# State-space stage of a decoder kernel: a loop in 28 coarse steps replaced by unrolled code in a finely listed order

### What does this kernel compute?

```python
zxbcdt = jnp.einsum('bld,de->ble', u, W_in)              # u = layernorm(x)
dt = jax.nn.softplus(dt_raw + dt_bias); A = -jnp.exp(A_log)
xBC_act = silu(conv_b + causal_conv4(xBC))                # then x, B, C are cut from it
h = dA[:, :, None, None] * h + (dt_t[:, :, None] * x_t)[..., None] * B_t[:, None, None, :]
y_t = jnp.einsum('bhpn,bn->bhp', h, C_t) + Dp[None, :, None] * x_t
y = layernorm(y) * ln_g + ln_b
y = sigmoid(einsum(y, gate_w) + gate_b) * y
return einsum(concatenate([silu(z0) * x0, y]), W_out)
```

### What was edited?

The four tile loops of the stage (GpSimd, ScalarE, TensorE, VectorE) are no longer hardware loops with 28 steps. They are unrolled over all 32 tiles by `weave`, with a list `AT` that gives each operation a place in a tile's course, and a distance of 200 places from a tile to the next; each engine issues its operations in the order of these places. All waits get constant values; `need_apart` and its extra increments fall away in these loops. Shared semaphores are split (one for each sub-tile or each tap of the convolution). A few joined steps become separate ones: the two differences, the two products with the mask, `xdt` and the `Dp` term, the parts of the reciprocal root. The statistics of y get a tile of their own (`sty`), and `bn_aggr` of the new x writes straight into `G.mv`, so that the copy that followed it is gone. The operations are otherwise the same, with the same shapes.

```diff
-    STEPS = 28
+    LAG = 200
+    AT = {"st0": 0, "z": 402, "thz": 425, "sz": 438, "x": 450, "st1": 453, "xbc": 466, "sk": 486, "pad": 489,
+          "h3": 514, "d0": 532, "ca0": 545, "dec0": 559, "cb0": 561, "ca1": 575, "cb1": 582, "d1": 586,
+          "cb2": 622, "ca2": 630, "dec1": 634, "thc": 643, "act": 664, "g": 682, "aT": 690, "gm": 697,
+          "xt": 706, "m0": 710, "xdt": 718, "m1": 721, "ydp": 739, "y0": 748, "y1": 763, "yd": 790, "bny": 811,
+          "agy": 849, "ym": 857, "yve": 861, "yr": 867, "ym2": 935, "yn": 942, "yT": 977, "ynT": 993,
+          "gate": 1018, "thg": 1057, "yg": 1075, "out": 1099, "add": 1139, "bn": 1160, "ag": 1171, "ve": 1179,
+          "rstd": 1184}
...
-        st, mvt = m.sb("st", [P, WAYS, SUBS, 6]), m.sb("mvt", [P, WAYS, SUBS, 2])
+        st, sty = m.sb("st", [P, WAYS, SUBS, 6]), m.sb("sty", [P, WAYS, SUBS, 6])
...
-            walk(pe, STEPS, step)
+            weave(LAG, AT, step)
...
-                if k == 2:
-                    for j in range(SUBS):
-                        ins = dve.tensor_tensor(mix[:, h, j, :, :], spread(upto[:, :], [P, H, SEQ]),
-                                                dta[:, bass.ds(t * SUBS + j, 1), :].rearrange("p o h -> p (o h)")
-                                                .unsqueeze(2).to_broadcast([P, H, SEQ]), ALU.mult)
-                    ins.then_inc(s_steps, 1)
+                for j in range(SUBS):
+                    if k == AT[f"st{j}"]:
+                        need(dve, s_y[j], t - WAYS + 1)
+                        dve.tensor_tensor(mix[:, h, j, :, :], spread(upto[:, :], [P, H, SEQ]),
+                                          dta[:, t * SUBS + j, :].unsqueeze(2).to_broadcast([P, H, SEQ]),
+                                          ALU.mult).then_inc(s_steps[j], 1)
...
-                if k == 24:
-                    stats_of_tile(dve, st[:, h, :, :], mvt[:, h, :, :], G.X, G.mv, t, s_add, s_stat, s_aggr, s_mv, PD)
-
-            walk(dve, STEPS, step)
+                if k == AT["bn"]:
+                    need(dve, s_add, t + 1)
+                    for j in range(SUBS):
+                        ins = dve.bn_stats(st[:, h, j, :], G.X[:, t * SUBS + j, :])
+                    ins.then_inc(s_stat, 1)
+                if k == AT["ag"]:
+                    need(dve, s_stat, t + 1)
+                    for j in range(SUBS):
+                        ins = dve.bn_aggr(G.mv[:, t * SUBS + j, :], st[:, h, j, :])
+                    ins.then_inc(s_mv, 1)
+
+            weave(LAG, AT, step)
```

More of the change, by code:

```diff
@@ L288, in ssd_phase @@
         s_xn, s_T, s_xnT, s_keep, s_dtm, s_rdt = (m.sem(n) for n in ("xn", "T", "xnT", "keep", "dtm", "rdt"))
+        s_ym2, s_ydp = m.sem("ym2"), m.sem("ydp")
         s_soft, s_edt, s_ldt, s_dt = (m.sem(n) for n in ("soft", "edt", "ldt", "dt"))
         s_z, s_x, s_thz, s_sz, s_skip = (m.sem(n) for n in ("z", "x", "thz", "sz", "skip"))
-        s_xbc, s_pad, s_conv, s_thc, s_act = (m.sem(n) for n in ("xbc", "pad", "conv", "thc", "act"))
+        s_xbc, s_pad, s_h3, s_thc, s_act = (m.sem(n) for n in ("xbc", "pad", "h3", "thc", "act"))
+        s_conv = [[m.sem(f"conv{c}{n}") for n in range(3)] for c in range(2)]
         s_aT, s_xt, s_g, s_gm, s_xdt = (m.sem(n) for n in ("aT", "xt", "g", "gm", "xdt"))
-        s_steps, s_diff, s_decay, s_mix, s_y = (m.sem(n) for n in ("steps", "diff", "decay", "mix", "y"))
+        s_steps, s_diff, s_decay, s_mix = ([m.sem(f"{n}{j}") for j in range(SUBS)] for n in ("steps", "diff", "decay", "mix"))
+        s_y = [m.sem(f"y{j}") for j in range(SUBS)]
         s_yd, s_ys, s_ya, s_yve, s_yr, s_ym, s_yn, s_yT = (m.sem(n) for n in
@@ L296, in ssd_phase @@
         s_ynT, s_gate, s_thg, s_yg, s_out, s_add = (m.sem(n) for n in ("ynT", "gate", "thg", "yg", "out", "add"))
-        s_stat, s_aggr, s_mv = m.sem("stat"), m.sem("aggr"), m.sem("mv")
+        s_stat, s_mv = m.sem("stat"), m.sem("mv")
         NW = 12
@@ L316, in step @@
             def step(k, t, h):
-                if k == 9:
-                    need_apart(pool, s_xt, t + 1, G.passed_pool)
+                subs = slice(t * SUBS, t * SUBS + SUBS)
+                if k == AT["xdt"]:
+                    need(pool, s_xt, t + 1)
                     pool.tensor_tensor(xdt[:, h, :, :].rearrange("p j (q e) -> p (j q) e", q=H),
                                        xt[:, h, :, :].rearrange("p j (q e) -> p j q e", q=H),
-                                       dt[:, bass.ds(t * SUBS, SUBS), :].unsqueeze(3).to_broadcast([P, SUBS, H, HP]),
+                                       dt[:, subs, :].unsqueeze(3).to_broadcast([P, SUBS, H, HP]),
@@ L323, in step @@
                                        ALU.mult).then_inc(s_xdt, 1)
+                if k == AT["ydp"]:
+                    need(pool, s_xt, t + 1)
                     pool.tensor_tensor(y[:, h, :, :], xt[:, h, :, :], spread(dp[:, :], [P, SUBS, W]),
-                                       ALU.mult).then_inc(s_xdt, 1)
-                if k == 13:
-                    need_apart(pool, s_ya, t + 1, G.passed_pool)
+                                       ALU.mult).then_inc(s_ydp, 1)
+                if k == AT["yve"]:
+                    need(pool, s_ya, t + 1)
@@ L329, in step @@
                     pool.tensor_scalar(yve[:, h, :], ymv[:, h, :, 1], LN_EPS, None, ALU.add).then_inc(s_yve, 1)
+                if k == AT["yr"]:
                     need(pool, s_yve, t + 1)
                     pool.tensor_tensor(yr[:, h, :], yve[:, h, :], G.mhalf[:, 0:SUBS], ALU.pow).then_inc(s_yr, 1)
+                if k == AT["ym"]:
+                    need(pool, s_ya, t + 1)
                     pool.tensor_scalar(ym[:, h, :], ymv[:, h, :, 0], -1.0, None, ALU.mult).then_inc(s_ym, 1)
+                if k == AT["ym2"]:
@@ L333, in step @@
                     need(pool, s_yr, t + 1)
[L334 to L340, removed]
+                    need(pool, s_ym, t + 1)
+                    pool.tensor_tensor(ym[:, h, :], ym[:, h, :], yr[:, h, :], ALU.mult).then_inc(s_ym2, 1)
@@ L341, in _ @@
+                if k == AT["ve"]:
+                    need(pool, s_mv, t + 1)
+                    pool.tensor_tensor(G.var_eps[:, subs], G.mv[:, subs, 1], G.eps[:, 0:SUBS], ALU.add).then_inc(s_eps, 1)
+                if k == AT["rstd"]:
+                    need(pool, s_eps, t + 1)
+                    pool.tensor_tensor(G.rstd[:, subs], G.var_eps[:, subs], G.mhalf[:, 0:SUBS], ALU.pow).then_inc(s_rstd, 1)
+            weave(LAG, AT, step)
             pool.wait_ge(s_rstd, NTILE)
@@ L372, in _ @@
             act.activation(ldt[:, :, :], edt[:, :, :], ACT.Ln, bias=1.0).then_inc(s_ldt, 1)
[L374 to L378, removed]
             def step(k, t, h):
                 lo, hi = pb[h]
-                if k == 0:
+                if k == AT["thz"]:
                     need(act, s_z, t + 1)
                     act.activation(both(th[:, h, :, :]), flat(hi[:, :, :]), ACT.Tanh, scale=0.5).then_inc(s_thz, 1)
-                if k == 4:
+                if k == AT["pad"]:
                     need(act, s_xbc, t + 1)
                     act.activation(pad[:, h, :, :, :].rearrange("p c b s -> p (c b) s")[:, :, 3:],
-                                   hi[:, :, :].rearrange("p q (b s) -> p (q b) s", b=2), ACT.Copy)
+                                   hi[:, :, :].rearrange("p q (b s) -> p (q b) s", b=2), ACT.Copy).then_inc(s_pad, 1)
+                if k == AT["h3"]:
+                    need(act, s_xbc, t + 1)
                     for c in range(2):
@@ L392, in step @@
                                              scale=convh[:, c, 3:4], bias=convh_b[:, c:c + 1])
[L393 to L398, removed]
+                    ins.then_inc(s_h3, 1)
+                for j in range(SUBS):
+                    if k == AT[f"dec{j}"]:
+                        need(act, s_diff[j], t + 1)
+                        act.activation(mix[:, h, j, :, :].rearrange("p a b -> p (a b)"), flat(lo[:, :, :]),
+                                       ACT.Exp).then_inc(s_decay[j], 1)
+                if k == AT["thc"]:
+                    for c in range(2):
+                        need(act, s_conv[c][2], t + 1)
                     act.activation(both(th[:, h, :, :]), both(cv[:, h, :, :]), ACT.Tanh).then_inc(s_thc, 1)
-                if k == 9:
+                if k == AT["xt"]:
                     need(act, s_aT, t + 1)
@@ L403, in step @@
                                    ACT.Copy).then_inc(s_xt, 1)
-                if k == 16:
-                    need_apart(act, s_ym, 2 * t + 2, G.passed_act)
+                if k == AT["yn"]:
+                    need(act, s_ym2, t + 1)
                     for j in range(SUBS):
@@ L409, in step @@
                     ins.then_inc(s_yn, 1)
-                if k == 17:
+                if k == AT["ynT"]:
                     need(act, s_yT, t + 1)
@@ L415, in step @@
                     ins.then_inc(s_ynT, 1)
-                if k == 19:
+                if k == AT["thg"]:
```

(120 more changed lines are left out.)

### Where does the old version spend its time?

One profiled execution on the slowest core, in us unless ns is written; L12 is line 12 of the kernel. 1 busy time (PEld: TensorE's weight loads), 2 busy tenths in 40 slices (PEclk: granted clock), 3 DMA queues, 4 the chain that ended last, 5 costly groups with the idle time before them and its releaser, 6 DMA issues. The chain is left out here.

```text
span 1638.9 us, 32066 instructions
## 1 busy us (share of the span) xinstructions
PE 1256.9 (77%) x10835; PEld 962.7 (59%) x10843; DVE 1268.1 (77%) x3559; ACT 868.7 (53%) x1803; POOL 592.3 (36%) x790
## 2 busy tenths in 40 slices
PE   0879999999998699998568687857999999524423
PEld 0857767777776477775346465635777777412213
DVE  6568888888885399997445554538999999659986
ACT  0744554455553355553235253547999999453423
POOL 3014444444443355553000010135667676200013
PEclk9989999999998799997558777978999999856755
DMA  3100000000000100000400000000000000000002
GB/s 107 30 1 1 1 0 0 0 0 0 0 0 1 44 21 24 20 18 13 145 1 2 2 2 1 3 13 7 14 14 17 14 14 16 14 0 0 0 26 77
DMA packets 30220, 27.23 MB, mean 17 GB/s; under 512 B 3836, under 2 KB 27295, under 8 KB 30114
## 3 DMA queue, kind: packets, MB, share of 16 engines
q1 hardware_dynamic: 27728, 23.70, 4.9%
q10 hardware_dynamic: 2386, 2.15, 0.4%
HBM read 21.65 MB, written 4.19 MB: 16 GB/s over the span
## 5 line engine op out<-in xcount | busy, mean ns | idle before, releaser
L1000 POOL TENSOR_TENSOR g_var_eps<-g_mv,g_eps 128x8 f32<-128x8 f32 x8 | 1.6, 203 | 283.1 <-DVE g_mv L1251 283.1
L407 ACT ACTIVATE a_y<-a_y,a_ym,a_yr 128x224 f32<-128x224 f32 x64 | 33.2, 565 | 87.1 <-POOL a_ym L335 87.1
L399 ACT ACTIVATE a_th<-a_cv 128x512 f32<-128x512 f32 x32 | 20.2, 630 | 98.0 <-DVE a_cv L593 98.0
L498 PEld LDWEIGHTS a_p<-a_xdt,a_mix 64*64 64x64 f32 x2048 | 62.4, 135 | 15.7 <-issue 15.7
L1501 PE MATMUL d_p<-d_hc,e_gate_up 128*128 128x256 f32 x256 | 70.2, 397 | 1.8 <-ACT d_hc L1452 0.8
L1517 PE MATMUL d_p<-e_down,d_mm 128*128 128x128 f32 x512 | 70.4, 280 | 1.3 <-DVE d_mm L1601 1.3
L451 PE MATMUL a_p<-a_mix,a_after 128*128 128x512 f32 x128 | 70.7, 635 | 0.7 <-ACT a_mix L377 0.7
L320 POOL TENSOR_TENSOR a_xdt<-a_xt,a_edt 128x448 f32<-128x448 f32 x32 | 30.8, 961 | 110.1 <-ACT a_xt L402 109.5
L1508 PE MATMUL d_p<-d_hc,e_gate_up 128*128 128x256 f32 x256 | 69.4, 394 | 0.1
L593 DVE SCALAR_TENSOR_TENSOR a_cv<-a_pad,a_convh,a_th 128x256 f32<-128x256 f32 x128 | 59.0, 482 | 10.3 <-ACT a_th L391 8.0
L498 PE MATMUL a_p<-a_xdt,a_mix 64*64 64x28 f32 x2048 | 65.7, 217 | 1.0 <-issue 0.4
(11 more groups left out here) (292 smaller groups left out, 4356.7 us busy)
## 6 DMA issues: line engine op xcount, KB each, us to landing
b_ctxT<-in_ctxT SPq DMA_DIRECT2D x32, 128.0 KB, 2.0
c_f<-in_f SPq DMA_DIRECT2D x4, 1024.0 KB, 12.7
d_ctxT<-in_ctxT SPq DMA_DIRECT2D x32, 128.0 KB, 2.0
out_x<-g_X SPq DMA_DIRECT2D x16, 256.0 KB, 2.3
a_w_in<-in_w_in SPq DMA_DIRECT2D x1, 516.0 KB
c_result<-in_wvT ACTq DMA_DIRECT2D x1, 512.0 KB, 5.1
c_result<-in_wout ACTq DMA_DIRECT2D x1, 512.0 KB, 7.2
e_gate_up<-in_gate_up SPq DMA_DIRECT2D x1, 512.0 KB, 5.7
```

Of the source, the lines that this page charges most:

```text
L407: ins = act.activation(y[:, h, j, :], y[:, h, j, :], ACT.Identity, scale=yr[:, h, j:j + 1], bias=ym[:, h, j:j + 1])
L498: ins = pe.matmul(flat(lo[:, :, :])[rows, at:at + HP], mix[rows, h, j, q, :], xdt[rows, h, j, HP * q:HP * q + HP], start=True, stop=True)
```

### What were the times without the change?

| what | before |
|---|---|
| median of three runs | 1646.46 us (1639.92 to 1648.59) |
| the profiled execution's own time | 1640.73 us |
| its span in the profile | 1638.9 us |
| TensorE matmuls busy over the span (PE) | 77% |
| VectorE busy over the span (DVE) | 77% |
| ScalarE (ACT), GpSimd (POOL) | 53%, 36% |

### What was predicted before the run?

It took the order in which nearly full TensorE and VectorE meet as the bound: 13.04 us a tile falling to about 12.2 saves 0.8 us over about 30 tiles, 25 us, giving 1622 us, range 1604 to 1641.

### What happened to the run time?

Run time went down by 3.2%.

| | before | after |
|---|---|---|
| median | 1647.53 us (four runs, 1639.92 to 1650.05) | 1593.07 us (four runs, 1590.37 to 1595.88) |
| ratio after to before | | 0.9677, 95% interval 0.9641 to 0.9713 |
| span in the profile | 1638.9 us | 1591.1 us |
| from the first tile's z matmuls to the last tile's (31 steps) | 408.1 us, 13.16 a tile | 362.4 us, 11.69 a tile |
| from there to the stage's last matmul | 42.4 us | 34.4 us |

The kernel became 54 us faster by the medians. In the two traces the changed stage is 450.5 and 396.8 us long, 53.7 us apart: 45.7 lie in the steady part and 8.0 behind the last tile's first matmuls. (The spans differ by 47.8 us only, since the stages behind took some 5 us longer in this one profile; the untouched recurrence, from its first matmul to the first of the next stage, took 343.8 us before and 349.1 after.)

What follows compares the result with a forecast made beforehand.

Steps and rivals of the forecast that it cites:

- The two waits of TensorE: Tile loop: waits for normalised y and activated convolution, 13.4 and 12.1 us in 300, can go; 1.11 us a tile.
- The period: Tile loop: about 12.2 us a tile expected instead of 13.04, saving 0.8 us a tile, 25 us over about 30 tiles.
- the floor: TensorE's tile time without its two waits: 0.913 x 13.04, about 11.9 us.
- The copy of the statistics: VectorE in the tile loop: the copy goes, 10.5 us in 300, or 0.48 us a tile, with 3.3 us idle before it.
- Filling and draining: Start and end of the changed stage: stay as they are, since the chain through one tile is the same.

Runs made afterwards that it cites:

- the repaired chain of the old order: New code in the old order, with y's transposes and their copy at step 18 not 17, gate matmuls and tanh at 20 not 19; 1665.98 us.

### Why the prediction fell short

The forecast was 1622 us, at least 1604, and the kernel took 1593.1: the direction was right, and the gain of 25 us was a little under half of the 54.

**What the gain is.** The main cause is the finer order, which lets TensorE work without a stop in the middle of the stage: with the same new code in the old order the kernel took 1627.3 us, 34 us more than with the new one. The second cause is that the loop is written out. The old code in its old order, unrolled and otherwise unchanged, took 1623.3 us against 1646.2, which is 23 us less (15 to 28 by the interval of the ratio). The length of the stage in the traces divides the gain without the other stages' scatter of some 5 us: 450.5 us before, 444.3 unrolled with the spare increments kept, 431.8 unrolled without them, and 395.8 in the new order, with the copy of the statistics still there. So the loop itself was worth 6 us, the increments, each an instruction of its own behind its wait, 12.5 us (18 by the medians), and the order 36 us. Each length is from one trace. The split operations and finer semaphores came together with the new order; by themselves, in the old order, they gained nothing (435.6 us).

**The two waits of TensorE: right, but only one of them by the order.** The forecast took its gain from TensorE's waits for the normalised y and for the activated convolution, 1.11 us a tile. Both are gone after the change, and TensorE is busy for 100 us in 100 in the middle of the stage. The wait for the normalised y needs the order: with the four transposes of y moved ahead of the 64 small matmuls, and nothing else, it was back (23.1 us in 31 tiles) and the time was 1625.9 us. The wait for the activated convolution did not need it, as told below under the form of the loop.

**The period: mis-sized.** This is the step that failed: the sum took "a period of about 12.2 us, between the floor of 11.9 and the present one, since a listed order rarely meets every wait". Measured from first tile to last it is 11.69 us, in the middle 11.61. The order did meet every wait, and the floor was wrong. The floor was 91.3% of 13.04 us, TensorE's busy share before, as if busy time were work. The same matmuls then ran in 11.6 us. The time of the weight loads stayed the same: before, 71.0% of 13.04 are 9.3 us a tile; after, 80.3% of 11.61 are 9.3 too. The Trainium skill (Perfetto Trace Analysis, Identifying the Most-Contended Engine) says that the matmuls' busy share is no good measure of how near TensorE is to its limit, and names the weight loads' share among the measures to use instead. The trace agrees: the matmuls' busy time shrank by 0.3 us a tile, the weight loads' stayed at 9.3.

**The form of the loop: left out.** No term of the sum stood for the waits on registers and the increments behind them, although the trace before shows VectorE paused for 0.15 us between dependent instructions (the statistics behind the sum). Where the loop is written out it pauses for 0.03 us. Unrolled alone, the wait of TensorE for the activated convolution fell from 16.8 to 2.8 us, with the order unchanged: part of what looked like an effect of the order was one of the loop's form.

**The copy of the statistics: of no worth.** It was taken as 0.48 us a tile off VectorE. With the copy put back in the new order the kernel took 1588.1 us, no more than without it, and in the old order it was 1623.3 us with it and 1627.3 without (there with the split operations as well). Its 477 ns were mostly not its own: it took 170 ns where GpSimd rested, as it did in every tile of the new order, and in the kernel before it mostly began beside a GpSimd product and ended with it.

**Filling and draining: not as before.** The forecast left them unchanged. From the last tile's first matmuls to the stage's end it took 42.4 us before and 34.4 after. In that stretch the granted clock was 0.80 before and 1.00 after, and a group of gate matmuls in it took 3.75 us before against 1.98 after: the engine ran a part of it at the lower of its two levels, 1.2 GHz, after stops of up to 2.3 us. TensorE was busy for 33.2 us of the stretch before and for 28.2 after, so about 5 of the 8 us are slower matmuls and 3 are shorter waits. The other kernels' tails follow the clock and not the order alone: 42.0 us at 0.80 with the new code in the old order, 37.7 at 0.91 with the loop only unrolled, 36.2 at 0.95 with the transposes of y moved. Why the clock fell in some of these tails and not in others stays open.

**The sum as it should have been.** 1.47 us a tile over 31 steps are 45.7 us; of the 1.47, 1.03 are idle time of TensorE and 0.44 a shorter busy time; with the 8.0 us of the tail this makes 53.7 us.

### What carries over to other kernels?

Where two engines are both nine tenths busy, look for the few waits of the fuller one that recur in every tile, and order all engines anew with the durations of the trace: one group of four transposes in the wrong place was worth 33 us here, and moving one chain of the old order by hand made that 39 us slower. Don't take an engine's busy share as its floor. Before crediting an order, write the loop out with the old one: here 19 to 23 us belonged to the loop's form, 12 to 18 of them to increments on instructions of their own, and part of that stood in the trace as waits for other engines.

### What did the runs show of the hardware?

- A wait that is carried by an increment of its own delays the next VectorE instruction by about 0.12 us: 0.15 us from the end of the sum to the statistics with it, 0.03 without. At four places in 28 tiles this would be 13 us, an estimate, if all of it lay on the path; the stage measured 12.5 us longer with the increments of all engines kept.
- VectorE's instructions stretch while GpSimd works. Two lines of the timeline of the kernel before, with GpSimd at rest for most of it, and two of the kernel after:

```profile
329.40 1.29 DVE L613 TENSOR_TENSOR a_mix<-a_mix,a_gm 128x512 f32<-128x512 f32 x2
330.48 1.01 POOL L320 TENSOR_TENSOR a_xdt<-a_xt,a_edt 128x448 f32<-128x448 f32 x1 [1.86 <-ACT a_xt L402]
```

```profile
386.45 2.07 DVE L639 TENSOR_TENSOR a_mix<-a_mix,a_gm 128x512 f32<-128x512 f32 x2
387.04 0.94 POOL L330 TENSOR_TENSOR a_xdt<-a_xt,a_edt 128x448 f32<-128x448 f32 x1 [1.37 <-ACT a_xt L418]
```

  The same two products took 1.29 us with 0.2 us of GpSimd's product beside them, and 2.07 with all 0.94 us of it. The Trainium skill (SBUF — State Buffer, Who interferes with whom) says that a VectorE instruction with two inputs in SBUF contends with a GpSimd instruction that reads SBUF, since its second input comes through a read interface that both share. The trace agrees: the products took 0.78 us longer with 0.73 us more of GpSimd's beside them. The mean of the group was 855 ns before, 1077 after, and 1100 with the new code in the old order, so it does not hang on the new order. A part of VectorE's 98% is then stretched instructions, and its busy share, too, is not work alone.
- VectorE's copy of the statistics ended with the GpSimd product beside which it began. In the kernel before:

```profile
304.13 1.13 POOL L324 TENSOR_TENSOR a_y<-a_xt,a_dp 128x448 f32<-128x448 f32 x1
304.38 0.91 DVE L155 TENSOR_SCALAR g_mv<-a_mvt 128x4 f32 x1 [0.15 <-DVE a_mvt L152]
```

  The product ends at 305.26 us and the copy at 305.29. From 200 to 400 us it was so in eleven tiles of fifteen: the copy took 0.28 to 0.92 us and ended 0.02 or 0.03 us behind the product. In the other four GpSimd had no instruction beside it, and it took 0.17.
- With the repaired chain of the old order the mean granted clock was 0.93 in the middle of the tile loop, where it was 1.00 in the kernels before and after. There TensorE ran short stretches at the lower of its two levels: at 261 us, behind stops of 0.45 and 0.42 us, two matmuls that take 1.02 us elsewhere took 2.07. Recurring stops alone don't decide it: the kernel before stood still for 1.1 us in each tile and kept 1.00 from 200 to 500 us.
